# The low half of the first tile's turned GELU ahead of the second tile's gate, on VectorE in stage three

## What was changed

In the loop of stage three on VectorE, `gelu_low` of the first tile of pair p stands before `gate` of its second tile. Nothing else is changed.

```
--- before.py
+++ after.py
@@ -1851,10 +1851,10 @@
                             mix(n, 0)
                         if q == 0:
                             feed_weights_low()
+                        if p:
+                            gelu_low(p, 0)
                         if ptwo:
                             gate(p, 1)
-                        if p:
-                            gelu_low(p, 0)
                         if ptwo:
                             gelu_sum(p, 1)
                         if n:
```

## The program it belongs to

```
x = x + gnn(layernorm(x))     # two GATConv layers (4 heads x 256), ReLU after each, then h @ Wfc + bfc
x = x + ffn(layernorm(x))

def gat_conv(x, W, a_src, a_dst, b):            # over 10,000 random edges and a self loop per node
    h = (x @ W).reshape(n, 4, 256)
    e = leaky_relu(al_s[src] + al_d[dst], 0.2); w = exp(e - segment_max(e)[dst])
    return segment_sum(h[src] * w / denom[dst], dst) + b

def ffn(x):                                     # 8 experts, 512 -> 64 -> 512 each
    p = top_2(softmax(x @ Wg)), normalised
    for i in (0, 1):
        h = gelu((x * p[i]) @ W1[e] + b1[e])    # for all 8 experts: 512 columns
        out += sum_e h @ W2[e] + sum_e b2[e]
```

## Baseline

| | us |
|---|---|
| timed runs, median (lowest, highest) | 2933.07 (2932.03, 2935.69) |
| the profiled execution | 2922.39 |
| its span, first to last instruction | 2920.6 |
| TensorE busy | 2808.6 (96%) |
| VectorE busy | 2257.7 (77%) |
| ScalarE busy | 1192.1 (41%) |
| GpSimd busy | 880.0 (30%) |

### One profiled run, no edit

One profiled execution on the slowest core, in us unless ns is written; L12 is line 12 of the kernel. 1 busy time (PEld: TensorE's weight loads), 2 busy tenths in 40 slices (PEclk: granted clock), 3 DMA queues, 4 the chain that ended last, 5 costly groups with the idle time before them and its releaser, 6 DMA issues.

```text
span 2920.6 us, 49538 instructions
## 1 busy us (share of the span) xinstructions
PE 2808.6 (96%) x17426; PEld 2616.0 (90%) x17427; DVE 2257.7 (77%) x5910; ACT 1192.1 (41%) x2565; POOL 880.0 (30%) x1298
## 2 busy tenths in 40 slices
PE   8999999799999999999999789999999999999997
PEld 8999999699999999999999678888888888888886
DVE  5876854578778778787787588888888888888885
ACT  3232222232232232322322256565565565655652
POOL 1570075111111111111110143443444434434431
PEclk9999999799999999999999799999999999999999
DMA  4643344433333343343332444554554545545542
GB/s 179 201 147 132 126 132 154 160 113 131 122 128 128 111 141 127 110 134 124 122 130 89 142 122 122 141 150 121 144 141 124 159 125 136 151 122 144 146 103 45
DMA packets 161683, 385.39 MB, mean 132 GB/s; under 512 B 41109, under 2 KB 41125, under 8 KB 161422
## 3 DMA queue, kind: packets, MB, share of 16 engines
q1 hardware_dynamic: 87822, 246.67, 24.7%
q0 software_dynamic: 62368, 125.09, 18.3%
q10 hardware_dynamic: 11232, 10.31, 1.2%
HBM read 279.02 MB, written 104.53 MB: 131 GB/s over the span
## 4 chain that ended last, share of the span: by engine, by line
PE 76%; DVE 11%; POOL 4%; issue 4%; ACT 4%; DMA 1%; SPq 0%; POOLq 0%; DVEq 0%
PE banks L685 39%; PE bank L685 23%; PE banks L842 4%; PE banks L851 2%; DVE mixed L1611 2%; DVE mixed L1589 2%; POOL stat_c L610 2%; ACT ffn_v L2113 1%; POOL stat_c L612 1%; PE banks L803 1%; PE bank L825 1%; PE banks L998 1%; PE banks L697 1%; DVE ffn_v L1779 1%; ACT xn L2098 1%
## 5 line engine op out<-in xcount | busy, mean ns | idle before, releaser
L1996 ACT ACTIVATE hT_hi<-banks 128x512 fp32r<-128x512 f32 x316 | 171.2, 592 | 621.0 <-PE banks L851 620.8
L582 POOL DMA_INDIRECT HG<-table,slot_meta x158 | 194.6, 1232 | 655.9 <-DVE mixed L1603 610.4
L685 PE MATMUL banks<-w_hi,hT_lo 128*128 128x344 f32 x1264 | 328.3, 321 | 0.0
L685 PE MATMUL banks<-w_lo,hT_hi 128*128 128x344 f32 x1264 | 328.0, 320 | 0.0
L685 PE MATMUL banks<-w_hi,hT_hi 128*128 128x344 f32 x1264 | 327.6, 320 | 0.0
L1980 ACT ACTIVATE T<-HG,small_f 128x256 f32<-128x256 f32 x632 | 265.3, 497 | 136.2 <-DVE small_f L1577 136.2
L1611 DVE SCALAR_TENSOR_TENSOR mixed<-banks,small_f,mixed 128x256 f32<-128x256 f32 x632 | 261.8, 476 | 57.3 <-PE banks L842 57.3
L685 PE MATMUL bank<-wfc_hi,hT_hi 128*128 128x512 f32 x632 | 262.7, 416 | 7.5 <-DVE x L1755 5.6
L1619 DVE SCALAR_TENSOR_TENSOR hT_lo<-banks,hT_hi 128x512 fp32r<-128x512 f32 x316 | 202.1, 680 | 83.9 <-ACT hT_hi L1996 83.8
L685 PE MATMUL bank<-wfc_hi,hT_lo 128*128 128x512 f32 x632 | 250.1, 396 | 0.0
L685 PE MATMUL bank<-wfc_lo,hT_hi 128*128 128x512 f32 x632 | 249.0, 394 | 0.0
(11 more groups left out here) (275 smaller groups left out, 7487.9 us busy)
## 6 DMA issues: line engine op xcount, KB each, us to landing
HG<-table SPq DMA_DIRECT2D x78, 1032.0 KB, 7.5
table<-rowa SPq DMA_DIRECT2D x79, 516.0 KB, 3.0
table<-rowb SPq DMA_DIRECT2D x79, 516.0 KB, 4.2
xin<-bfc_bc POOLq DMA_DIRECT2D x79, 256.0 KB, 4.8
x<-fb_twice POOLq DMA_DIRECT2D x79, 256.0 KB, 11.2
xa<-in_x SPq DMA_DIRECT2D x39, 512.0 KB, 4.8
xin<-in_x SPq DMA_DIRECT2D x78, 256.0 KB, 2.7
out<-x SPq DMA_DIRECT2D x78, 256.0 KB, 2.1
```

The source lines that it names most:

```text
L582: pool.indirect_dma_start(out=HG[s.b][:, u, 1, :], out_offset=None, in_=table, in_offset=bass.IndirectOffsetOnAxis(ap=index[u], axis=0), b ...
L685: ins = pe.matmul(o, l[:, k, :], r[:, k, a:z], start=(k == 0 and i == 0), stop=(k == last and i == 2), skip_group_check=True)
L1996: act.activation(hT[u][0][:, 4 * half:4 * half + 4, :].rearrange("p k n -> p (k n)"), bank[3 + half], ACT.Relu).then_inc(relu_hi, 1)
```

## On the chip

The edit cost 0.52% of the run time.

| | before | after |
|---|---|---|
| timed runs, median (lowest, highest), 4 each | 2932.55 (2929.03, 2935.69) | 2948.09 (2944.07, 2951.13) |
| the profiled execution | 2922.39 | 2944.07 |
| its span | 2920.6 | 2942.4 |

The changed kernel is slower: ratio 1.0052, 95% interval 1.0035 to 1.0070. The forecast was 2948.4.

A forecast was written before the change was run, and what follows sets the result against it. A ring of waits in stage three, with TensorE holding 15 us per pass, was taken as the bound; with nearly all passes long, 38 x 0.39 + 0.5 = 15.3 us on 2933.1 gave 2948.4, range 2937 to 2956.

The forecast's parts named there:

- (1): TensorE's second feed-forward product, long pass: needs both gate and gT_lo, so it starts where it did, 0.0 us.
- long pass: Stage-three loop pass of 31.07 us, with a GpSimd inverse-root step of 1.09 us; 15 in the profiled execution.
- (2): Second product, short pass: moved subtraction waits for the GELU's high half, gate queued behind; +0.14 us.
- short pass: Stage-three loop pass of 30.57 us, where the same GpSimd step takes 0.58 us; some 23 of 38.
- (3): TensorE's next projection: second tile's residual comes 0.61 late, exceeds its 0.22 us cover; 0.39 us wait per long pass.
- (4): Second tile's statistics, normalisation, gathers, gsum and low half come later but stay covered; cost 0.
- the ring: Stage three's per-pass chain of waits: gT_lo, TensorE for 15 us, residual, GpSimd, ScalarE, VectorE; any insertion lengthens every pair.
- (5): Last pass of the loop: subtraction waits for the high half ahead of the gate; +0.5 us once.
- the profiled mix: Profiled execution's 15 long and 23 short passes; forecast 18.5 us slower, or 2951.6 on the timed runs.
- more long passes: Rival: timed runs had the profile's mix and all become long; 26.8 us, 2959.9, half flip 2955.7; chance 9%.
- hidden cover: Rival: residual's wait before the projection is not last, or release is quicker; 2933.6 to 2936.8; chance 8%.
- the root chain falls the other way: Rival: GpSimd and VectorE shift against each other, all passes become short; 1.6 us, 2934.7; chance 7%.

The follow-up runs named there:

- e1: Changed kernel with the second tile's residual addition (L1755) put ahead of its gelu_sum on VectorE; 2927.71, ratio 0.9988 to the kernel before.
- the two doses: Kernel before plus one extra unused VectorE operation ahead of the second tile's residual: 512 columns 2934.09 (1.0015), 128 columns 2932.09 (1.0007).
- e2: Changed kernel with the first tile's normalisation on ScalarE put behind the GELU of the pair before's first tile; 2935.47, ratio 1.0019 to the kernel before.
- e5: Kernel before plus one extra unused 512-column VectorE operation right ahead of the second tile's residual; 2934.09, ratio 1.0015.
- e6: Kernel before, without the swap, with the second tile's residual addition put ahead of its gelu_sum; 2930.32, ratio 0.9998.
- e3: Kernel before with the first tile's normalisation on ScalarE put behind the GELU of the pair before's first tile; 2911.58, ratio 0.9940.
- e8: Kernel before with the first tile's normalisation behind that GELU and the next pair's first aggregation shares on ScalarE; 2904.55, ratio 0.9911.

## Review

### Why the prediction was right, point by point

**(1) The start of the second product.** Forecast: no gain and no loss. Counted from VectorE's first operation behind the mix, the product started 2222.96 - 2220.56 = 2.40 later before and 2230.17 - 2227.87 = 2.30 after. In a long pass it gained 0.10 and not 0. Before, the release stood 0.15 behind the end of gT_lo; after, the gate ends at 2230.12 and TensorE goes at 2230.17, 0.05 behind. I had used 0.15 for each release. It holds for the third of three waits in a row, gT_lo, and not where the last to come is the first in the list; that this is the reason was only argued.

**(2) The short pass.** Forecast: the subtraction starts 0.14 late, and so does the product. The first half is right. In the short pass shown above VectorE's mix ends at 2288.55 + 1.66 = 2290.21 and the subtraction starts at 2290.26; in the long pass, where nothing holds it up, it starts 0.08 before the mix ends (2227.87 against 2227.95). That is 0.13 late. Only 0.04 of it reached the product, since (1) gave 0.10 back: TensorE's wait there went from 0.64 to 0.70. The prediction also expected this wait to be 1.3 us in short passes. It had read the wait of 1.13 in a long pass alone and took the short ones to be alike.

**(3) The lost cover.** The mechanism is shown by e1 (taken away, the loss goes) and by the two doses (0.20 is free, 0.60 costs 0.30). The size was off. The cover is 0.30, not 0.22, since TensorE goes 0.05 behind the residual and not 0.15. In the mean over the profile, a long pass grew from 31.06 to 31.37, by 0.31 where 0.39 was forecast, and a short one from 30.58 to 31.03, by 0.45 where 0.53 was.

**(4) What else is pushed.** Nothing else entered the ring. With the residual's addition early and all the rest of the swap in place (e1), the pass is 30.77 in the mean, as before. The second tile's statistics do come later, and whether that moved the mix of passes is not shown.

**(5) The drain.** Forecast 0.5 us. The part behind the last transposes grew by 3.9 us, but most of that is TensorE's clock. The sums by stretch (us, busy time and count of PE, PEld, DVE, ACT and POOL, granted clock, DMA share, GB/s) of the drain, in the kernel before, the kernel after, e2 with the changed drain, and e5 with the old one:

```profile
2885.00:2897.00 12.00, 7.03 (x44) 6.02 (x44) 5.56 (x13) 3.75 (x7) 2.09 (x6) 1.00 0.13 23
```

```profile
2903.00:2916.00 13.00, 7.77 (x35) 6.86 (x36) 5.64 (x14) 3.81 (x6) 2.34 (x6) 0.78 0.12 21
```

```profile
2895.00:2907.00 12.00, 6.84 (x44) 6.03 (x44) 5.56 (x13) 3.69 (x6) 2.24 (x6) 1.00 0.13 23
```

```profile
2892.00:2905.00 13.00, 8.46 (x37) 7.61 (x38) 5.55 (x13) 3.50 (x5) 2.03 (x6) 0.74 0.12 21
```

In this stretch the granted clock fell to its lower level (1.2 GHz: 0.50 from 2907 to 2910 us in the kernel after) for a part of the time with the changed order (0.78) and with the old one (0.74), and it stayed up with either (1.00). So the fall does not need the change; what decides it no run here shows. Between the last L803 and the end, e2 (swapped, clock up) has 77.1 us and the kernel before 76.2. The 0.9 between them is the part that is not the clock's, and e2's later normalisation may have a share in it.

**The sum, and its luck.** The forecast for the profiled mix was 18.5 us, and 37 periods grew by exactly 18.5. Two errors cancelled. By the measured prices the old mix would give 15 x 0.31 + 22 x 0.45 = 14.6, where the forecast's prices give 17.5 for the same periods. Most of the rest is that 26 passes were long after and 15 before: 11 short passes became long, 31.37 - 31.03 = 0.34 each, 3.7 us. The timed forecast, 2948.4 against 2948.09, was as lucky. It took nearly all passes as long, at 0.39 each; at the measured 0.31 the same reading gives 38 x 0.31 + 0.5 = 12.3 us and 2945.4. The rival "more long passes" has happened in part, beside the forecast and not in its place. The rival "hidden cover" is refuted by the gap of 0.71, which stands in all 38 passes; "the root chain falls the other way" did not happen.

**The step that I had only argued.** I read the timed runs before as nearly all long, because 23 x 0.50 us came near the 10.7 us between the profile and the median. That is not borne out. The kernel before ran at about 2930 in the later sets, and its near twin e6 was profiled at 2930.05 with 20 long passes of 36 and 80.2 us behind the last L803, where the kernel before has 15 and 76.2. The profile before was a fast one in both, the mix and the clock of the drain. The timed difference of 15.5 us therefore holds the price of the passes (14.6 by the old mix, 12 if nearly all were long) and some shift of the mix that cannot be separated in runs without a profile.

### What to carry to other kernels

Two operations that must both be done before the same wait can be ordered for free as to that wait; ask what starts behind each of them. The one that another engine is waiting for (here the gate, with 1.06 us of GELU, the sum, the ReLU's low half and a bank's release behind it) goes first, and the one with no other reader goes into the time in which the first engine's answer is out.

A wait that no view lists can still be 0.3 us from appearing. Compute its slack from the two timelines (end of the releaser, start of the waiter) before anything is put in front, and take the release from a row of the same kind of wait.

Where a ring of waits runs over several engines, look for the member that is in it only through its place in an engine's list. Here it was a normalisation in front of a GELU; two lines moved gave 0.9%.

### What the runs showed of the hardware that I had not expected

One GpSimd step of one column (L610) took 0.34 us, or 0.58 to 0.63, or 1.09, by where it fell against VectorE. GpSimd in a long pass after, and VectorE beside it:

```profile
2216.73 0.34 POOL L610 TENSOR_SCALAR stat_c<-stat_c 128x1 f32<-128x1 f32 x1
2217.18 0.55 POOL L612 TENSOR_SCALAR stat_c<-stat_c 128x1 f32<-128x1 f32 x1
2217.82 1.09 POOL L610 TENSOR_SCALAR stat_c<-stat_c 128x1 f32<-128x1 f32 x1
```

```profile
2217.59 1.66 DVE L1561 SCALAR_TENSOR_TENSOR GS_lo<-G,small_f,GS_hi 128x256 fp32r<-128x256 f32 x4
```

The 1.09 us lie wholly beside L1561, which has two large inputs in SBUF. The Trainium skill ("SBUF — State Buffer", section "Who interferes with whom") says that such an instruction and a GpSimd instruction that reads SBUF exclude each other. These rows agree in that the step is longer there. But 1.09 us is more than two of the four instructions of L1561 (0.48 us each, 0.40 from start to start), and why the step waits for more than one of them is not shown.

That this step makes the long passes is shown twice. In the profile before, the 15 long passes are the 15 in which it took 1.09 us, and in the one after, the 26 are the 26. And in e3, where the chain is out of the ring, it took 1.09 us in 25 of 36 passes, and these are no longer than the rest (30.44 and 30.48 us):

```profile
2207.06 1.09 POOL L610 TENSOR_SCALAR stat_c<-stat_c 128x1 f32<-128x1 f32 x1
```

What decides it from pass to pass is too small a shift to be followed here. The two lengths are 0.3 to 0.5 us apart, and their mix differed from profile to profile (13 to 26 long ones of 36 with the normalisation early, 4 in e5) in a way that no run here explains. With the chain out of the ring only one length is left. The timed runs of e3 and e8 also lie closer together: e8 from 2904.43 to 2905.98, the kernel before beside it from 2925.66 to 2935.51. Those of e2 do not (2932.07 to 2939.82), so the mix is not all that spreads them.
